# Ids of the first two pairs spread by TensorE, two early table steps, and id rows with a gap in a DLRM tower

## The diff under test

- Ten ids rows of pairs 0 and 1 are loaded once to ten partitions and turned into floats. A matmul of a column of the identity, broadcast to 128 columns, by these rows spreads one feature's ids to all partitions in PSUM, and ScalarE stores them as integers. The broadcast transfers of the first ten selections go.
- The first three tables are taken in two steps for pairs 0 and 1: one table, then two, where it was one, one and one. The places in the plan of the early table splits and clumps move accordingly.
- In the two id slots, the rows of steps 0 and 2 (three tables each) are 258 elements apart, not 256, so that VectorE's input is three separate runs of 256.

```diff
-SINGLES = [len(STEPS) + j for j in range(len(STEPS[0][0]))]
-STEPS += [([f], STEPS[0][1]) for f in STEPS[0][0]]
+FIRST_TABLE, NEXT_TABLES = len(STEPS), len(STEPS) + 1
+STEPS += [(STEPS[0][0][:1], STEPS[0][1]), (STEPS[0][0][1:], STEPS[0][1])]
...
+APART = (0, 2)
+ROW_APART = COLS + 2
...
-SELECTIONS = [(i, q) for q in SINGLES for i in (0, 1)]
-NSINGLE = len(SELECTIONS)
+SELECTIONS = [(0, FIRST_TABLE), (1, FIRST_TABLE), (0, NEXT_TABLES), (1, NEXT_TABLES)]
+NDIVIDED = len(SELECTIONS)
 SELECTIONS += [(0, 1), (1, 1), (0, 2), (0, 3), (1, 2), (1, 3)]
...
+SPREAD_BY_PE = len(SELECTIONS) - (PAIRS - 2) * len(STEP_ORDER)
...
-    out = [("lead", 0, HALF_CHUNKS), ("table_hi", 0, 0), ("table_lo", 0, 0), ("lead", HALF_CHUNKS, THIRDS),
-           ("table_hi", 0, 1), ("table_lo", 0, 1), ("table_hi", 1, 1)]
-
-    early = {at: [("table_hi", k, 1)] for at, k in ((12, 2), (22, 3), (32, 4), (42, 5), (50, 6), (54, 7), (58, 8), (62, 9))}
+    out = [("ids", 0), ("ids", 1), ("lead", 0, HALF_CHUNKS), ("table_hi", 0, 0), ("table_lo", 0, 0),
+           ("lead", HALF_CHUNKS, THIRDS), ("table_hi", 0, 1), ("table_lo", 0, 1), ("ids", 2), ("ids", 3)]
+
+    early = {at: [("table_hi", k, 1)]
+             for at, k in ((6, 1), (12, 2), (20, 3), (25, 4), (30, 5), (33, 6), (37, 7), (41, 8), (45, 9))}
     early.update({at: [("table_lo", k, 1)]
-                  for at, k in ((9, 1), (20, 2), (28, 3), (37, 4), (45, 5), (53, 6), (57, 7), (61, 8), (65, 9))})
-    for at, step in ((51, clump(0, 0)), (55, clump(0, 1)), (59, clump(0, 2)), (63, clump(0, 3))):
+                  for at, k in ((7, 1), (13, 2), (22, 3), (27, 4), (31, 5), (35, 6), (39, 7), (43, 8), (47, 9))})
+
+    for at, u in ((18, 4), (23, 5), (34, 6), (36, 7), (44, 8), (60, 9)):
+        early[at] = early.get(at, []) + [("ids", u)]
+    for at, step in ((34, clump(0, 0)), (38, clump(0, 1)), (42, clump(0, 2)), (46, clump(0, 3))):
         early[at] = early.get(at, []) + step
...
-        spread = sb("spread", [P, SPREAD_SLOTS, WIDEST * COLS], i32)
+        spread = sb("spread", [P, SPREAD_SLOTS, WIDEST * ROW_APART], i32)
...
+                if SELECTIONS[u][1] in APART:
+                    return spread[0:partitions, place, :].rearrange("p (n b) -> p n b", b=ROW_APART)[:, 0:n, 0:COLS]
...
+        def spread_banks(u):
+
+            n = len(STEPS[SELECTIONS[u][1]][0])
+            return [(bank_g[j // 2], j, min(2, n - j)) for j in range(0, n, 2)]
...
-            load_first_ids(sp, 0)
-            load_table(sp, 0)
-            load_first_ids(sp, 1)
-            load_table(sp, 1)
-            load_single_ids(sp, 0)
-            load_single_ids(sp, 1)
-            load_table(sp, 2)
+            sp.dma_start(ids_two_i, ids_select[0:2, :, :].rearrange("i n b -> n i b")).then_inc(s_two, 16)
+            for k in range(3):
+                load_table(sp, k)
             sp.dma_start(ids_all[:, 2:TILES, :], ids_gather[:, 2:TILES, :]).then_inc(s_ids_rest, 16)
-            for k in range(3, 10):
+            load_table(sp, 3)
+            load_dense(0)
+            for k in range(4, 10):
                 load_table(sp, k)
-                if k == 3:
-                    load_spread(sp, NSINGLE)
-                    load_dense(0)
-                elif k == 6:
-                    load_spread(sp, NSINGLE + 1)
...
+            def spread_ids(u):
+
+                i, q = SELECTIONS[u]
+                if u == 0:
+                    pe.wait_ge(s_two_r, 2)
+                else:
+
+                    pe.wait_ge(s_ids_act, u)
+                for dst, first, n in spread_banks(u):
+                    for j in range(n):
+                        k = STEP_AT[q] + first + j
+                        last = nc.tensor.matmul(dst[:, j * COLS:(j + 1) * COLS], ident_r[0:NSEL, k:k + 1].to_broadcast([NSEL, P]),
+                                                ids_two[:, i, :], start=True, stop=True)
+                last.then_inc(s_ids_pe, 1)
...
+            def store_ids(u):
+                if place_before(u) is not None:
+                    act.wait_ge(s_onehot, CHUNKS_BEFORE[place_before(u) + 1])
+                act.wait_ge(s_ids_pe, u + 1)
+                for src, j, n in spread_banks(u):
+                    last = store(ids_of(u, P)[:, j:j + n, :], src[:, 0:n * COLS].rearrange("p (n b) -> p n b", n=n))
+                last.then_inc(s_ids_act, 1)
...
+            dve.wait_ge(s_ident, 1)
+            nc.vector.tensor_copy(ident_r[0:NSEL, :], ident[0:NSEL, 0:NSEL]).then_inc(s_two_r, 1)
+            dve.wait_ge(s_two, 16)
+            nc.vector.tensor_copy(ids_two, ids_two_i).then_inc(s_two_r, 1)
...
-                if c == 0 and SELECTIONS[u][1] == SINGLES[0]:
-                    dve.wait_ge(s_first[SELECTIONS[u][0]], 16)
+                if c == 0 and u < SPREAD_BY_PE:
+                    dve.wait_ge(s_ids_act, u + 1)
```

More of the change, by code:

```diff
@@ L35 @@
 SELECTIONS += [(i, q) for i in range(2, PAIRS) for q in STEP_ORDER]
+SPREAD_BY_PE = len(SELECTIONS) - (PAIRS - 2) * len(STEP_ORDER)
 PLACES = SPREAD_SLOTS + 3
-PLACE_OF = [i for _ in SINGLES for i in (0, 1)] + [2, 3, 0, 4, 1, 0]
+PLACE_OF = [0, 1, 0, 1, 2, 3, 0, 4, 1, 0]
 PLACE_OF += [(u + 1) % SPREAD_SLOTS for u in range(len(PLACE_OF), len(SELECTIONS))]
-EARLY_IDS = NSINGLE + 2
 CHUNKS_BEFORE = [sum(STEPS[q][1] for _, q in SELECTIONS[:u]) for u in range(len(SELECTIONS) + 1)]
-NARROW = CHUNKS_BEFORE[NSINGLE]
+NARROW = CHUNKS_BEFORE[2]
 THIRDS = HOT_SLOTS * WIDEST
@@ L106, in place_before @@
 def place_before(u):
-    return max((v for v in range(u) if PLACE_OF[v] == PLACE_OF[u]), default=None)
+    return max((v for v in range(u) if PLACE_OF[v] == PLACE_OF[u] and u >= NDIVIDED), default=None)
 def use_of_place(u):
-    return sum(PLACE_OF[v] == PLACE_OF[u] and SELECTIONS[v][1] not in (SINGLES[0], SINGLES[-1]) for v in range(u + 1))
+    return PLACE_OF[SPREAD_BY_PE:u + 1].count(PLACE_OF[u])
 def splits_until(k, half=1):
@@ L125, in hot_place @@
         return number % THIRDS // WIDEST, number % WIDEST * COLS
-    return (number + 1) % HOT_SLOTS, 0
+    return (number - NARROW) % HOT_SLOTS, 0
 def builds_after(number):
@@ L141, in chunks_of @@
     out = [("select", u, c) for c in range(STEPS[q][1])]
-    more = [("spread", u + 2)] if EARLY_IDS <= u + 2 < len(SELECTIONS) else []
-    at = 1 if u + 2 <= EARLY_IDS + 2 else 6
+    more = [("spread", u + 2)] if SPREAD_BY_PE <= u + 2 < len(SELECTIONS) else []
+    at = 6
     return out[:at] + more + out[at:] + [("evict", u, 0), ("evict", u, 1)]
@@ L193, in plan @@
     last = PAIRS - 1
-    out = [("lead", 0, HALF_CHUNKS), ("table_hi", 0, 0), ("table_lo", 0, 0), ("lead", HALF_CHUNKS, THIRDS),
-           ("table_hi", 0, 1), ("table_lo", 0, 1), ("table_hi", 1, 1)]
-    early = {at: [("table_hi", k, 1)] for at, k in ((12, 2), (22, 3), (32, 4), (42, 5), (50, 6), (54, 7), (58, 8), (62, 9))}
+    out = [("ids", 0), ("ids", 1), ("lead", 0, HALF_CHUNKS), ("table_hi", 0, 0), ("table_lo", 0, 0),
+           ("lead", HALF_CHUNKS, THIRDS), ("table_hi", 0, 1), ("table_lo", 0, 1), ("ids", 2), ("ids", 3)]
+    early = {at: [("table_hi", k, 1)]
+             for at, k in ((6, 1), (12, 2), (20, 3), (25, 4), (30, 5), (33, 6), (37, 7), (41, 8), (45, 9))}
     early.update({at: [("table_lo", k, 1)]
-                  for at, k in ((9, 1), (20, 2), (28, 3), (37, 4), (45, 5), (53, 6), (57, 7), (61, 8), (65, 9))})
-    for at, step in ((51, clump(0, 0)), (55, clump(0, 1)), (59, clump(0, 2)), (63, clump(0, 3))):
+                  for at, k in ((7, 1), (13, 2), (22, 3), (27, 4), (31, 5), (35, 6), (39, 7), (43, 8), (47, 9))})
+    for at, u in ((18, 4), (23, 5), (34, 6), (36, 7), (44, 8), (60, 9)):
+        early[at] = early.get(at, []) + [("ids", u)]
+    for at, step in ((34, clump(0, 0)), (38, clump(0, 1)), (42, clump(0, 2)), (46, clump(0, 3))):
         early[at] = early.get(at, []) + step
-    singles = [step for u in range(NSINGLE) for step in chunks_of(*SELECTIONS[u])]
-    out += weave(singles + chunks_of(0, 1) + chunks_of(1, 1) + chunks_of(0, 2) + chunks_of(0, 3), early) + [("w1",)]
+    divided = [step for u in range(NDIVIDED) for step in chunks_of(*SELECTIONS[u])]
+    out += weave(divided + chunks_of(0, 1) + chunks_of(1, 1) + chunks_of(0, 2) + chunks_of(0, 3), early) + [("w1",)]
     out += weave(chunks_of(1, 2) + chunks_of(1, 3), {1: clump(1, 0), 4: clump(1, 1), 7: clump(1, 2), 18: clump(1, 3)})
@@ L294, in dlrm_tower @@
         y = sb("y", [P, TILES])
+        ident_r = sb("ident_r", [P, NSEL], f32r)
         stage = products_all[:, :, :].rearrange("p m b -> p (m b)")[:, 0:STAGES * 8 * D] \
             .rearrange("p (k d) -> p k d", k=STAGES)
+        ids_two_i = dense[0:NSEL, 1:3, :].bitcast(i32)
+        ids_two = packed_hi[0:NSEL, 0:2, :]
         raw10 = hidden[:, :, :].rearrange("p c b -> p (c b)")[:, 0:10 * D]
@@ L313, in dlrm_tower @@
         s_ids, s_ids_rest = sem("s_ids"), sem("s_ids_rest")
-        s_first = [sem(f"s_first{i}") for i in range(2)]
```

(35 more changed lines are left out.)

## What the kernel has to compute

```python
e = jnp.stack([tbl_0[ids[:, 0]], ..., tbl_25[ids[:, 25]]], axis=1)
all_vecs = jnp.concatenate([dense_proj[:, None, :], e], axis=1)
interactions = jnp.einsum('bnd,bmd->bnm', all_vecs, all_vecs)
rows, cols = np.triu_indices(27, k=1)
z = jnp.concatenate([dense_proj, interactions[:, rows, cols]], axis=1)
h = jnp.concatenate([z, dense_proj], axis=1)
h = jnp.maximum(h @ W_top1 + b_top1, 0.0)
h = jnp.maximum(h @ W_top2 + b_top2, 0.0)
y = h @ W_top3
```

## The kernel as it stood

| what | before |
|---|---|
| median of 3 runs | 369.67 us (369.59 to 370.44) |
| profiled execution | 370.99 us, span 369.2 us |
| TensorE matmul busy | 341.6 us, 93% |
| VectorE busy | 219.3 us, 59% |
| ScalarE busy | 192.7 us, 52% |
| GpSimd busy | 266.3 us, 72% |
| moved by DMA | 39.89 MB, mean 108 GB/s |

### Profiler output for the unedited kernel

The page is one execution under the profiler, slowest core; times in us unless marked ns, Lnnn a source line. Parts: engine busy times, 40 slices in busy tenths (PEclk is TensorE's granted clock), DMA queues, the critical chain, the costliest instruction groups (busy, mean ns, idle before and its releaser), DMA issues.

```text
span 369.2 us, 13942 instructions
## 1 busy us (share of the span) xinstructions
PE 341.6 (93%) x6144; PEld 309.4 (84%) x6144; DVE 219.3 (59%) x455; ACT 192.7 (52%) x329; POOL 266.3 (72%) x276
## 2 busy tenths in 40 slices
PE   2769999989999999999999999999999999998986
PEld 1658988878779998899998999899998999786776
DVE  4888998745563576366674576455673576424242
ACT  2335846657563555463664565553664565446431
POOL 6778777777777787777877787777877787775330
PEclk9988999999999999999999999999999999999999
DMA  6999865433433323333332334333432323232110
GB/s 164 249 249 248 210 189 158 139 85 73 113 108 82 93 76 121 93 99 82 111 105 81 97 80 113 100 98 83 112 105 75 101 79 101 71 74 54 25 24 1
DMA packets 24514, 39.89 MB, mean 108 GB/s; under 512 B 6807, under 2 KB 15367, under 8 KB 24454
## 3 DMA queue, kind: packets, MB, share of 16 engines
q0 software_dynamic: 8576, 16.89, 18.1%
q1 hardware_dynamic: 11846, 13.20, 15.2%
q10 hardware_dynamic: 4032, 8.91, 7.7%
HBM read 35.87 MB, written 0.01 MB: 97 GB/s over the span
## 4 chain that ended last, share of the span: by engine, by line
PE 79%; DVE 7%; DMA 7%; ACT 3%; issue 2%; SPq 1%; ACTq 0%; DVEq 0%
PE bank_s L522 39%; PE bank_g L553 13%; PE bank_m L572 8%; PE bank_t L537 7%; PE bank_m L615 6%; DMA products<-in_tbl 6%; PE bank_m L561 3%; DVE onehot L771 3%; DVE lo L754 2%; DMA vecs<-products 1%; PE bank_s L615 1%; ACT vecs L638 1%; PE bank_s L572 1%; ACT hi L638 1%; PE bank_s L561 1%
## 5 line engine op out<-in xcount | busy, mean ns | idle before, releaser
L492 POOL DMA_INDIRECT gathered<-in_tbl,ids_all x256 | 258.5, 1010 | 79.0 <-issue 76.5
L522 PE MATMUL bank_s<-onehot,hi 125*128 125x256 f32 x656 | 177.8, 307 | 16.1 <-DVE lo L754 8.5
L771 DVE TENSOR_SCALAR onehot<-spread,row 125x768 fp32r<-125x768 int32 (+1 forms) x278 | 134.0, 522 | 58.7 <-PE bank_s L522 51.0
L522 PE MATMUL bank_s<-onehot,lo 125*128 125x256 f32 x656 | 166.6, 288 | 0.1
L522 PEld LDWEIGHTS bank_s<-onehot,hi 125*128 125x128 f32 x656 | 127.6, 195 | 23.8 <-issue 9.9
L522 PEld LDWEIGHTS bank_s<-onehot,lo 125*128 125x128 f32 x656 | 128.4, 196 | 0.7 <-issue 0.3
L638 ACT ACTIVATE vecs<-bank_t 128x512 f32<-128x512 f32 x64 | 78.0, 1218 | 47.9 <-PE bank_t L537 39.0
L782 DVE COPY products<-bank_g 26x416 f32<-26x416 f32 x64 | 37.7, 589 | 49.0 <-PE bank_g L553 44.3
L553 PEld LDWEIGHTS bank_g<-vecs 128*26 128x26 f32 x4096 | 45.2, 103 | 20.6 <-issue 18.6
L553 PE MATMUL bank_g<-vecs 128*26 128x26 f32 x4096 | 56.1, 191 | 4.8 <-issue 3.7
L638 ACT ACTIVATE vecs<-bank_s 128x256 f32<-128x256 f32 (+1 forms) x116 | 48.9, 592 | 7.2 <-PE bank_s L522 6.9
(11 more groups left out here) (60 smaller groups left out, 187.5 us busy)
## 6 DMA issues: line engine op xcount, KB each, us to landing
spread<-in_ids_select ACTq DMA_DIRECT2D x20, 384.0 KB
gathered<-in_tbl,ids_all POOLq DMA_INDIRECT x256
products<-in_tbl SPq DMA_DIRECT2D x8, 448.0 KB
dense<-in_dense_t SPq DMA_DIRECT2D x8, 128.0 KB
spread<-in_ids_select ACTq DMA_DIRECT2D x7, 128.0 KB
packed<-products SPq DMA_DIRECT2D x14, 64.0 KB
products<-in_w_pairs SPq DMA_DIRECT2D x1, 768.0 KB, 4.3
packed<-products SPq DMA_DIRECT2D x42, 4.5 KB
```

What stands on the lines that cost most here:

```text
L492: pool.indirect_dma_start(out=gathered[:, t % 2, SLOT_OF_GROUP[g] + j, :], out_offset=None, in_=tables[f - 1][:, :], in_offset=bass.Indire ...
L522: last = nc.tensor.matmul(dst[:, at:at + COLS], part[0:SEL_P, c * D:(c + 1) * D], onehot[0:SEL_P, slot, column + j * COLS:column + (j + 1) ...
L771: nc.vector.tensor_scalar(onehot[0:SEL_P, slot, column:column + n * COLS].rearrange("p (k b) -> p k b", k=n), ids_of(u, SEL_P), rows[0:SEL ...
```

## Measured

The kernel now needs 2.2% more time.

The changed kernel takes 379.53 us (median of six runs, 375.58 to 382.78) where the kernel before took 370.02 us, and each of the six is above the highest of the kernel before, 370.48 us: it is slower. Two of the six, 381.85 and 382.78 us, are more than 1.5% above the fastest and are left out of the ratio, which goes by the means of the others: 1.0223, 95% interval 1.0186 to 1.026. The profiled execution was the quickest of the six, 375.58 us with a span of 373.8 us, so its trace shows 4.6 us of the loss and not all of it.

What follows compares the result with a forecast made beforehand. TensorE, busy 235.38 of 240 us from 100 to 340 us, was taken as the bound, so the gain had to come at the start: -5.5 - 1.5 + 3.7 = -3.3, and about 0.4 us from wider one-hots, giving 366.0 us, range 362.5 to 370.0.

Steps and rivals of the forecast that it cites:

- a three-table chunk gives VectorE 1.5 us of TensorE time, so this mostly hides: VectorE's 112 one-hots with the gap: about 0.4 us more each, mostly hidden behind TensorE's 1.5 us a chunk.
- The size of the slowdown: VectorE, one-hots of 768 elements whose rows have the gap: about 0.4 us slower each, on 112 of them.
- 3.3 us net at the start: TensorE's start: -5.5 idle, -1.5 clock, +3.7 spreading matmuls, a sum of -3.3 us.
- 5.5 us of idle time: TensorE, 10 to 30 us: 5 to 6 us of its 6.3 us idle go as broadcast ids leave the transfers.
- 1.5 us of clock: TensorE at the start: about 1.5 us gained from the granted clock staying up; it was down to 0.84.
- 3.7 us for 20 spreading matmuls: TensorE at the start: 20 matmuls at 0.26 us, 5.3 us, about six in idle time, leaving 3.7 us on the path.
- waits for the low part of a table: TensorE, 10 to 30 us: its longest waits, 8.5 us in four, for a part that follows the table's transfer.
- GpSimd keeps ahead, and the gain reaches the end: GpSimd's gathers, 1010 ns each: less disturbed by slower reads, they stay ahead of a TensorE 4 us earlier.
- The way to slower that was named: One-hots late whenever VectorE also copies products: a tenth of 112 x 0.4 us, 4.5 us, no start gain: 373 us; slower 0.17.

## Review

### Why the prediction was wrong

The forecast was 366.0 us, faster; the kernel became 2.2% slower, and the median of 379.53 us lies above the range that ended at 370.0 us.

**The main cause is the gap in the id rows.** The prediction priced it at next to nothing; alone it costs 2.3%. The old kernel with the gap alone took 377.82 us, against 370.16 us without it in the same set of runs (ratio 1.0232, interval 1.0177 to 1.0286), as much as the whole change, and the changed kernel without the gap took 370.81 us (ratio 1.0015). With the gap, VectorE's 160 one-hots of 768 elements that read the id slots, 112 of which have the gap, go from a mean of 633 to 889 ns. Filling the same rows by one run of bytes a partition, with half the packets on that queue, left the time at 377.96 us, so the cost is not in the transfers; what is left is VectorE's reading.

**The step that failed: "a three-table chunk gives VectorE 1.5 us of TensorE time, so this mostly hides".** The 1.5 us came from six matmuls of 0.26 us, the busy time of two groups of records divided by their number. But the records of one group overlap those of the other: in the trace of before, selection matmuls start 0.12 us apart, and 18 of them, three chunks, take 2.35 us in the chain, 0.78 us a chunk (start, us, what):

```profile
62.86 2.35 PE bank_s L522 x18
...
201.89 0.28 PE L522 MATMUL bank_s<-onehot,hi 125*128 125x256 f32 x1
202.01 0.28 PE L522 MATMUL bank_s<-onehot,lo 125*128 125x256 f32 x1
```

VectorE with the gap needs 0.92 us a chunk, so it falls behind TensorE within a run of chunks; without the gap a one-hot starts every 0.53 us. The size of the slowdown, about 0.4 us a one-hot, was forecast well.

**Where it did not hide, first part: the early stretch.** In the first 100 us VectorE also splits tables and packed products, and in the change it is busy 92% of the time from 10 to 60 us. At tile 4 (about 115 us) the changed kernel is 0.5 us ahead of the kernel before, where three kernels that run this stretch without the gap are 4.5 to 6.2 us ahead: 4.0 to 5.6 us are lost. Between 98 and 106 us the chain runs through one-hots of 0.92 us and the splits behind them, and TensorE waits 2.7 us for these splits, so this part of the loss is seen. A kernel without the gap but with a small extra compare ahead of each of these one-hots, 0.91 us of VectorE a chunk, lost 8.7 to 10.4 us up to the same place. That fits VectorE's longer queue but doesn't prove it: the extra compare reads row by row too, and part of that loss is a lower granted clock (0.83 from 110 to 120 us).

**Second part: the steady stretch, whose mechanism stays open.** From tile 5 to tile 13 the selection that was thought to be at risk loses only about 1 us of 89. But the small Gram products (the pair products, 26 columns each) took 31.5 to 34.1 us in the four kernels with the gap (the change, the old kernel with the gap alone, the gap filled by one run of bytes, the gap from the fifth pair on), and 27.5 to 27.8 us in the three with neither the gap nor the extra compare (before, no gap, no gap and four gathers fewer); the kernel with the extra compare took 28.2 us. In that kernel VectorE is as long at a chunk, and part of its reading is row by row, so neither by itself brings the delay; but TensorE also waited for gathers there, and a rival in the timing isn't ruled out. The delays stand inside runs of products, where nothing in the program waits. Of the 13 runs of 64 products that took over 1.5 us, 12 lie within 0.3 us of the start of a 16 KB fetch of instructions, against 73 of the 225 that took at most 1.0 us; whether TensorE waits for its instructions there, and why more often with the gap, wasn't tested.

**The gain at the start was there, about as large as forecast, but one reading behind it was wrong.** The prediction reckoned 3.3 us net at the start: 5.5 us of idle time and 1.5 us of clock gained, less 3.7 us for 20 spreading matmuls. Without the gap TensorE was 3.7 to 4.3 us ahead at tile 1 and 4.5 to 6.2 us ahead at tile 4, in three traces. The idle time was put down to waits for the low part of a table, 8.5 us; but 7.2 us of that was the wait ahead of TensorE's first matmul, before the stretch from 10 to 30 us that was meant, and was not won: the first selection starts at 8.12 us instead of 7.18. Between 10 and 30 us such waits were 1.0 us before and 1.5 after. What went there are 5.7 us of waits for ScalarE's stores, which stood behind table splits that waited for their transfers (4.18 us in one case). So the transfers were the right place to look, by another path than the one named. The granted clock stayed at 1.00 from 10 to 30 us where it had been 0.96 and 0.84, and three spreading matmuls took 0.54 us in the chain, not 0.8.

**"GpSimd keeps ahead, and the gain reaches the end" fails without the gap, and with it there is no gain to carry.** Without the gap TensorE waited 4.7 us for gathered rows, most of it in the last tile, and the time was that of the kernel before. With four of the 256 gathers left out as well it was 366.12 us; that this is the forecast time is luck, as the forecast had the gap and all gathers in it. The gap may help GpSimd a little, in the direction that was forecast: gathers took 1,000 instead of 1,013 ns, and the last one was issued at 335.5 and not 338.8 us. That is 3.3 us, against a loss of 11.9 us on TensorE up to tile 13 (from 5.4 us ahead to 6.5 us behind). All four kernels with the gap had 996 to 1,001 ns a gather, those without it or the extra compare 1,003 to 1,013, so the spread among the latter is nearly as large as the effect.

The way to slower that was named, late one-hots whenever VectorE has other work, was the right one for the early stretch; its 373 us were too low, since it had one tenth of 45 us exposed and no second place of loss (and 4.5 us on 369.67 us would be 374.2 us).

Why two elements between rows matter so much: contiguous, the three rows are one run of 768, and the trace has 0.62 us for such a one-hot; with the gap it has 0.99 us. The Trainium skill, on the page "VectorE: DVE Perf Modes", section "What auto-detection actually checks", says that the mode with two elements a cycle wants a single source and the destination in SBUF with outermost dimensions both even or equal. Three rows into one run of 768 are neither, and the trace agrees. The Trainium skill, on the page "SBUF — State Buffer", section "SBUF: two separate sides", says that VectorE in that mode locks GpSimd out of a shared port pair for a whole instruction, and that descriptors of GpSimd's transfers then come late. Here the traces agree in direction at most: fewer such reads gave 13 ns a gather, and the extra compare, which added reads row by row and left the others as they were, raised the mean to 1,102 ns, which that rule alone would not give.

### What to carry to other kernels

Whether a slower helper engine hides is judged by the interval at which the fed engine consumes (start to start of its instructions, or a run of the chain), never by the durations of pipelined records; here 0.12 us against 0.26 us turned "hidden" into "behind" in the early stretch. A change with two parts, one for each of two bounds, should be timed part by part: here one part gave TensorE a lead of 4 to 6 us, which the gathers took back at the end, and the other bought 3 us of gathers for 12 us of TensorE. An engine with a mean load of 59% can still be full where the critical stretch is.

### What the runs showed of the hardware that was not expected

- Small matmuls of 26 columns ran slower, by 4.0 to 6.6 us in a stretch of some 175 us, in each kernel whose id rows had the gap, though nothing in the program ties the two. The slowest runs of them, 12 of 13, lie beside the start of a 16 KB fetch of instructions; the cause was not found.
- An extra compare of 252 elements in three rows (468 ns in the mean) ahead of one-hots that read without a gap raised GpSimd's mean gather from 1,013 to 1,102 ns, and cost TensorE 12.1 us of waits for gathers. The work that was added to VectorE also slowed the engine that nobody touched.
- With 2.8 us of idle time from 100 to 110 us, TensorE's mean granted clock was 0.94 there and 0.89 in the next ten in the kernel with the gap alone, while the changed kernel, with 2.9 us idle at the same place, kept 1.00 in its profiled execution.
